# Two quantised tiles transposed by TensorE instead of by DMA, and a reordered start

## The edit

Tiles x0 and x1 are transposed by TensorE with a bfloat16 identity into two PSUM banks, which ScalarE copies to `qxT`; the other x tiles still go by DMA. VectorE does the steps of the two quantisation scales ahead of the gate's total, and x0's constants are made by `exponents` on VectorE instead of by `magnitudes` on ScalarE. The unit w4, w5 comes before x2, x3 and its shift is done by GpSimd; GpSimd makes gate remainder 0 before x1's shift. TensorE takes the second piece of the gate before the transpose of the gate's total.

```diff
--- before.py
+++ after.py
@@ -96,6 +96,7 @@
         wlo = sb("wlo", [P, KT, G], F16)
         z2_split = gate_sb[:, 0:2, :].bitcast(F16).rearrange("p s (h d) -> p s h d", h=2)
         ident = sb("ident", [P, P], F32)
+        ident_bf = sb("ident_bf", [P, P], BF16)
         stats = sb("stats", [P, NT, 6], F32)
         mv = sb("mv", [P, NT, 2], F32)
         mv2_stats = sb("mv2_stats", [P, 2, 6], F32)
@@ -128,6 +129,7 @@
         prod = ps("prod", [P, BANK], F32)
         spread_banks = [prod[:, 0:P], scores[0][:, NC * BANK - P:NC * BANK]]
         trans = ps("trans", [P, BANK], F32)
+        qx_banks = [bank[:, 0:D // 2].bitcast(BF16) for bank in (prod, trans)]
 
 
         x_in = [sem(f"x_in{i}") for i in range(len(X_PIECES))]
@@ -139,6 +141,7 @@
         gss_zeroed = sem("gss_zeroed")
         ident_zeroed = sem("ident_zeroed")
         ident_done = sem("ident_done")
+        ident_bf_done = sem("ident_bf_done")
 
         st_done = sem("st_done")
         mv_done = sem("mv_done")
@@ -193,6 +196,8 @@
         quant_pool = sem("quant_pool")
 
         qx_landed = [sem(f"qx_landed{i}") for i in range(TB)]
+        qx_T = sem("qx_T")
+        qxT_done = sem("qxT_done")
         prod_done = sem("prod_done")
         xm_done = sem("xm_done")
         masked = [sem(f"masked{b}") for b in range(B)]
@@ -219,14 +224,16 @@
 
 
 
-        UNITS = [("x", 0, 1), ("w", 0, 2), ("w", 2, 2), ("x", 1, 1), ("x", 2, 2), ("w", 4, 2), ("w", 6, 2), ("x", 4, 2),
+        UNITS = [("x", 0, 1), ("w", 0, 2), ("w", 2, 2), ("x", 1, 1), ("w", 4, 2), ("x", 2, 2), ("w", 6, 2), ("x", 4, 2),
                  ("w", 8, 2), ("x", 6, 2), ("w", 10, 2), ("x", 8, 2), ("x", 10, 2),
                  ("w", 12, 2), ("x", 12, 2), ("w", 14, 2), ("x", 14, 2)]
         NFIRST = 8
         X0_UNIT, X1_UNIT, DVE_UNITS = 0, 3, 3
-        BY_EXPONENT = (1, 4)
+        BY_EXPONENT = (0, 1, 5)
+        W45_UNIT = 4
+        PE_QX = 2
         PE_Z2 = 3
-        DVE_SHIFTS = [0 if u == X1_UNIT else n for u, (_, _, n) in enumerate(UNITS)]
+        DVE_SHIFTS = [0 if u in (X1_UNIT, W45_UNIT) else n for u, (_, _, n) in enumerate(UNITS)]
         POOL_SHIFTS = [n - d for (_, _, n), d in zip(UNITS, DVE_SHIFTS)]
 
         def dve_shifts(u):
@@ -266,7 +273,7 @@
 
         def qx_landings(t):
 
-            return 16 * (t // TB + 1)
+            return 16 * sum(u % TB == t % TB for u in range(PE_QX, t + 1))
 
         def ahead(n, k):
 
@@ -329,7 +336,7 @@
                 sp.dma_start(out_rows[n], x_sb[:, n, :]).then_inc(stored, 16)
 
             for u in range(NFIRST):
-                if UNITS[u][0] == "x":
+                if UNITS[u][0] == "x" and UNITS[u][1] >= PE_QX:
                     transpose_qx(u)
 
             def step(n, b, j):
@@ -357,6 +364,9 @@
             pool.wait_ge(ident_zeroed, 1)
             pool.affine_select(out=ident[:, :], in_=ident[:, :], compare_op=ALU.not_equal, fill=1.0, base=0,
                                pattern=[[-1, P]], channel_multiplier=1).then_inc(ident_done, 1)
+            pool.wait_ge(ident_done, 1)
+            pool.tensor_copy(ident_bf[:, :], ident[:, :]).then_inc(ident_bf_done, 1)
+
             def gate_rest(k):
 
                 pool.wait_ge(gate_scaled_done, k + 1)
@@ -371,7 +381,10 @@
 
                 lo, hi = DVE_SHIFTS[u], UNITS[u][2]
                 pool.wait_ge(magic_done, u + 1)
-                pool.wait_ge(xval_done, u - X1_UNIT + 1)
+                if u == W45_UNIT:
+                    pool.wait_ge(wval_done, 6)
+                else:
+                    pool.wait_ge(xval_done, 1)
                 pool.tensor_tensor(source(u, lo, hi), source(u, lo, hi), magic[:, u % MS, lo:hi, :],
                                    ALU.add).then_inc(shifted_pool, 1)
 
@@ -390,6 +403,9 @@
 
                 _, first, n = UNITS[u]
                 for t in range(first, first + n):
+                    if t - TB < PE_QX:
+                        pool.wait_ge(qx_T, t - TB + 1)
+                        continue
                     pool.wait_ge(qx_landed[t % TB], qx_landings(t - TB))
 
             def add_mask_row(t):
@@ -470,12 +486,14 @@
             add_mask(1)
             add_mask(2)
             add_mask(3)
+            pool.wait_ge(w_quantised, 2)
+            gate_rest(0)
             shift(X1_UNIT)
             quantise(X1_UNIT)
             coefficients2(0, 0)
-            gate_rest(0)
+            shift(W45_UNIT)
+            quantise(W45_UNIT)
             coefficients2(1, 1)
-            quantise(4)
             quantise(5)
             quantise(6)
             coefficients2(2, 0)
@@ -528,6 +546,11 @@
                     wait_quantised(act, u - MS)
                 act.activation(magic[:, u % MS, 0:n, :], src[:, t:t + n, :], ACT.Abs, scale=qscale[:, s:s + 1]).then_inc(abs_done, 1)
 
+            def copy_qxT(n):
+
+                act.wait_ge(qx_T, n + 1)
+                act.copy(qxT[:, n, :, :], qx_banks[n].rearrange("p (k r) -> p k r", k=KT)).then_inc(qxT_done, 1)
+
             def layernorm2(n, slot, par):
                 act.wait_ge(coef2_done, n + 1)
                 act.activation(z2[:, slot, :], x_sb[:, n, :], ACT.Identity, bias=small2[:, par, 2:3],
@@ -609,27 +632,27 @@
             for i in range(NC):
                 gate_squares(i)
             act.wait_ge(gss_done, 3)
-            act.wait_ge(scales_done, 1)
-            magnitudes(X0_UNIT)
             act.wait_ge(scales_done, 2)
             values("w", 0, 2)
+            magnitudes(2)
+            copy_qxT(0)
             act.wait_ge(gscale_done, 1)
             gate_leading(0)
-            magnitudes(2)
             values("w", 2, 2)
+            gate_copy(0)
             gate_leading(1)
-            gate_copy(0)
             magnitudes(X1_UNIT)
             values("x", 1, 1)
             gate_leading(2)
-            values("x", 2, 2)
+            magnitudes(W45_UNIT)
+            values("w", 4, 2)
             gate_leading_last()
+            copy_qxT(1)
             layernorm2(0, 0, 0)
             leading(0, 0)
-            magnitudes(5)
-            values("w", 4, 2)
+            values("x", 2, 2)
+            magnitudes(6)
             layernorm2(1, 1, 1)
-            magnitudes(6)
             values("w", 6, 2)
             act.wait_ge(gb_loaded, 16)
             act.wait_ge(bias_scale_done, 1)
@@ -851,45 +874,44 @@
             ctx_max(3)
             ctx_scale[0]()
             x_scale[1]()
-            gate_scale[0]()
             x_scale[2]()
             ctx_scale[1]()
             x_scale[3]()
             ctx_scale[2]()
             x_scale[4]()
             ctx_scale[3]()
-            gate_scale[1]()
-            ctx_scale[4]()
-            gate_scale[2]()
             dve.wait_ge(scales_done, 1)
             dve.tensor_scalar(z2[:, ZR - 1, :], z_sb[:, 0, :], qscale[:, 0:1], None, ALU.mult).then_inc(x0val_done, 1)
-            gate_scale[3]()
-            magics(X0_UNIT)
-            gate_scale[4]()
+            ctx_scale[4]()
+            exponents(X0_UNIT)
+            gate_scale[0]()
             shifts(X0_UNIT)
-            gate_scale[5]()
+            gate_scale[1]()
             dve.wait_ge(shifted_dve, 1)
             dve.tensor_tensor(qx[:, 0, :], z2[:, ZR - 1, :], magic[:, X0_UNIT, 0, :], ALU.subtract).then_inc(x0_quantised, 1)
+            gate_scale[2]()
+            gate_scale[3]()
+            gate_scale[4]()
+            gate_scale[5]()
             exponents(1)
             shifts(1)
             quantise_w(1)
             magics(2)
             shifts(2)
             quantise_w(2)
+            magics(X1_UNIT)
             dve.wait_ge(amax_floor, 2)
             dve.tensor_scalar(deq[:, :], amax[:, 0:1], 1.0 / E4M3_MAX ** 2, amax[:, 1:2],
                               ALU.mult, ALU.mult).then_inc(deq_done, 1)
             gate_rest(1)
-            magics(X1_UNIT)
             dve.wait_ge(deq_done, 1)
             row_moments(0)
+            magics(W45_UNIT)
             gate_rest(2)
             gate_rest(3)
             rest(0, 0)
             row_moments(1)
-            exponents(4)
-            shifts(4)
-            magics(5)
+            exponents(5)
             shifts(5)
             magics(6)
             shifts(6)
@@ -940,12 +962,22 @@
         @block.tensor
         def _(pe):
             def product(n, b, slot):
-                pe.wait_ge(qx_landed[slot], qx_landings(n))
+                if n < PE_QX:
+                    pe.wait_ge(qxT_done, n + 1)
+                else:
+                    pe.wait_ge(qx_landed[slot], qx_landings(n))
                 if n % TB == 0:
                     wait_quantised(pe, unit_of("w", n + TB - 1))
                 for k in range(KT):
                     last = pe.matmul(prod[:, :], qxT[:, slot, k, :], qw[:, KT * b + k, :], start=k == 0, stop=k == KT - 1)
                 last.then_inc(prod_done, 1)
+
+            def transpose_qx(n):
+
+                wait_quantised(pe, (X0_UNIT, X1_UNIT)[n])
+                for k in range(KT):
```

(8 more changed lines are left out.)

## The program it belongs to

```python
# x: (4, 512, 512), ctx: (4, 512, 512), mask: (4, 1, 512), gate_w: (1251, 512), pool: (1250, 33, 512)
def fp8_quant_dequant(x):
    amax = jnp.max(jnp.abs(x))
    scale = 448.0 / jnp.maximum(amax, 1e-12)
    q = jnp.clip(x * scale, -448.0, 448.0).astype(jnp.float8_e4m3fn)
    return q.astype(jnp.float32) / scale

def xattn(inp, weight, bias):
    return jnp.einsum('bmk,bkn->bmn', fp8_quant_dequant(inp), fp8_quant_dequant(weight)) + bias

def ffn(x, gate_w, gate_b, vector_pool):
    scores = jnp.einsum('bsh,vh->bsv', x, gate_w) + gate_b
    max_idx = jnp.argmax(scores, axis=-1)
    replacement = vector_pool[jnp.minimum(max_idx, 1249), 16]
    return jnp.where((max_idx == 1250)[..., None], x, replacement)

x = x + xattn(layernorm(x), ctx, mask)
x = x + ffn(layernorm(x), gate_w, gate_b, pool)
```

## Baseline

| what | value |
|---|---|
| time, median of 3 runs | 200.98 us (200.5 to 203.75) |
| profiled execution, its own time / its span | 202.34 us / 200.5 us |
| TensorE matmul busy | 133.3 us (66%) |
| VectorE busy | 151.3 us (75%) |
| ScalarE busy | 90.4 us (45%) |
| GpSimd busy | 116.5 us (58%) |
| TensorE busy in 40 to 50, 50 to 60, 60 to 70, 70 to 80 us | 2.35, 5.71, 8.00, 8.21 us |
| TensorE busy in 80 to 90, 90 to 100, 100 to 110, 110 to 120, 120 to 130 us | 7.34, 9.95, 7.47, 9.31, 8.50 us |
| TensorE busy in each 10 us from 130 to 190 us | 9.95 to 10.00 us |
| VectorE busy in 90 to 100, 100 to 110, 110 to 120, 120 to 130 us | 9.79, 8.13, 8.19, 9.79 us |
| granted TensorE clock in 70 to 80 us / in every other 10 us from 30 to 190 us | 0.66 / 1.00 of full speed |

### Profiler output for the unedited kernel

How to read it: one execution, slowest core, us unless ns; L and a number is a source line. 1 busy time by engine, 2 the same in 40 slices (tenths; PEclk the granted TensorE clock), 3 DMA queues, 4 the chain that set the end, 5 groups by cost and what they waited for, 6 DMA issues and landing times.

```text
span 200.5 us, 2168 instructions
## 1 busy us (share of the span) xinstructions
PE 133.3 (66%) x687; PEld 72.6 (36%) x695; DVE 151.3 (75%) x236; ACT 90.4 (45%) x123; POOL 116.5 (58%) x135
## 2 busy tenths in 40 slices
PE   0000031513659579589949989799999999999900
PEld 0000030512434323435515445354554555455500
DVE  2769896895278999469969969969996966863551
ACT  2179844795063930675465455555542144030000
POOL 2487850804074752844996996996977454444350
PEclk9999999999999967999999999999999999999985
DMA  6999998599920110312374274724723923634143
GB/s 215 325 391 387 387 388 270 94 145 199 205 42 0 35 21 0 71 42 45 81 181 107 77 163 108 180 92 88 187 70 99 251 75 87 157 90 132 52 148 105
DMA packets 33609, 29.03 MB, mean 145 GB/s; under 512 B 23259, under 2 KB 23515, under 8 KB 33598
## 3 DMA queue, kind: packets, MB, share of 16 engines
q1 hardware_dynamic: 30734, 21.56, 36.8%
q0 software_dynamic: 2864, 7.34, 16.8%
HBM read 19.19 MB, written 4.19 MB: 117 GB/s over the span
## 4 chain that ended last, share of the span: by engine, by line
PE 35%; DVE 19%; DMA 18%; SPq 10%; POOL 7%; issue 5%; ACT 5%; DVEq 0%; POOLq 0%; ACTq 0%
PE scores L960 10%; PE scores L961 10%; PE scores L962 10%; DMA gate_sb<-in_L_ffn_gate_w 7%; DMA qxT<-qx 6%; SPq L284 5%; PE prod L947 5%; DVE ctx_sb L699 4%; DVE idx L918 3%; DVE sums L912 3%; DMA z2T<-gate_sb 2%; POOL qx L387 2%; DVE x_sb L708 2%; DVE mv_stats L716 2%; DMA z<-in_L_ffn_vector_pool,pool_row 2%
## 5 line engine op out<-in xcount | busy, mean ns | idle before, releaser
L960 PE MATMUL scores<-whi,z2T 128*128 128x512 f16 (+1 forms) x192 | 66.5, 346 | 5.7 <-DMA z2T<-gate_sb 4.2
L962 PE MATMUL scores<-whi,z2T 128*128 128x512 f16 (+1 forms) x192 | 66.3, 345 | 0.0
L961 PE MATMUL scores<-wlo,z2T 128*128 128x512 f16 (+1 forms) x192 | 66.2, 345 | 0.0
L545 ACT ACTIVATE trans<-x_sb,small 128x512 f32<-128x512 f32 x13 | 10.2, 782 | 48.1 <-POOL small L439 46.1
L488 POOL DMA_INDIRECT z<-in_L_ffn_vector_pool,pool_row x16 | 20.6, 1288 | 18.2 <-DVE pool_row L920 16.9
L970 PE MATMUL scores<-ident,gate_sb 128*128 128x128 f32 (+1 forms) x40 | 9.2, 417 | 32.5 <-DMA gate_sb<-in_L_ffn_gate_w 27.0
L960 PEld LDWEIGHTS scores<-whi,z2T 128*128 128x128 f16 x192 | 18.9, 98 | 25.3 <-DMA z2T<-gate_sb 6.1
L912 DVE CUSTOM_DVE_ANT_0 sums<-scores,gb 128x1251 f32<-128x1251 f32 x15 | 21.8, 1455 | 6.1 <-PE scores L962 6.1
L961 PEld LDWEIGHTS scores<-wlo,z2T 128*128 128x128 f16 x192 | 19.0, 99 | 16.3 <-issue 0.8
L962 PEld LDWEIGHTS scores<-whi,z2T 128*128 128x128 f16 x192 | 18.9, 98 | 16.1 <-issue 1.4
L947 PE MATMUL prod<-qw,qxT 128*128 128x512 bf16 x56 | 16.2, 410 | 10.9 <-DMA qxT<-qx 7.5
(11 more groups left out here) (87 smaller groups left out, 205.5 us busy)
## 6 DMA issues: line engine op xcount, KB each, us to landing
ctx_sb<-in_ctx SPq DMA_DIRECT2D x4, 1024.0 KB, 15.3
out<-x_sb SPq DMA_DIRECT2D x15, 256.0 KB, 2.4
x_sb<-in_mask_Bx1xS_ff POOLq DMA_DIRECT2D x3, 1024.0 KB, 15.8
x_sb<-in_x SPq DMA_DIRECT2D x4, 512.0 KB, 5.3
x_sb<-in_x SPq DMA_DIRECT2D x2, 1024.0 KB, 10.3
gate_sb<-in_L_ffn_gate_w SPq DMA_DIRECT2D x2, 1024.0 KB, 14.7
gb<-in_L_ffn_gate_b SPq DMA_DIRECT2D x1, 625.5 KB, 11.9
mask_sb<-in_mask_Bx1xS_ff SPq DMA_DIRECT2D x1, 256.0 KB, 12.0
```

Source lines behind the costliest of these rows:

```text
L960: pe.matmul(dst, z2lo[:, par, k, :], whi[:, k, lo:hi], start=k == 0, stop=False)
L961: pe.matmul(dst, z2hi[:, par, k, :], wlo[:, k, lo:hi], start=False, stop=False)
L962: last = pe.matmul(dst, z2hi[:, par, k, :], whi[:, k, lo:hi], start=False, stop=k == KT - 1)
```

## Forecast, written ahead of the run

A four-engine chain bounds the first 60 us, then score matmuls, with TensorE full from 130 us; VectorE may pace the stretch between. The second step's 8 us gain, partly lost again, gave 201.0 - 7.5 = 193.5 us, range 190 to 197.5 us.

## Timing with the edit

The kernel now needs 3.9% less time.

The changed kernel took 192.82 us (median of 4 runs, 192.52 to 193.37) beside 202.37 us before (4 runs, 200.5 to 204.27). The ratio is 0.9609, 95% interval 0.9566 to 0.9652; it leaves the two disturbed (slower) runs of the kernel before out, so it is not the quotient of the two medians: beside the mean of the other two, 200.74 us, the gain is 7.9 us, by the medians 9.6 us. The profiled executions took 192.52 and 202.34 us, with spans of 190.7 and 200.5 us.

The account below looks back on a forecast made before the run.

Parts of the forecast that it names:

- This step of the prediction: Start-up: with x0 off DMA, product(0) waits only for the context tiles, about 45.5 us, 6.5 us sooner.
- the second step near 64.5 us: Tile 1's first score matmul, 72.6 us before, was expected near 64.5 us, 8 us sooner.
- The reason given: Ahead of the second step: one 3.2 us shift of two context tiles leaves VectorE, and x2, x3 go first.
- some of that: VectorE's stretch: part of the second step's 8 us is lost again, its work per step being unchanged; the sum subtracts 7.5 us.
- 8.1 to 9.9: VectorE's busy time per 10 us between start-up and 130 us; that stretch might set its own pace.
- 55.3 us: First score after z2(0) is ready near 54.5 us; 60.6 us before, so 5.3 us gained.
- the wait for the gate remainder: GpSimd makes the 2.6 us remainder ahead of x1's shift and quantisation (1.15 us each), giving x1 at 50.4 us.
- The feared loss: GpSimd's extra 2.3 us shift and its stretching of VectorE's work delay the coefficients; middle stretch keeps its dates: 199 us.

## Review

### Why the prediction was right, and which of its steps were not

The dates below are counted in two ways: from the start of the profiled span, or, where it is said so or two kernels are compared, from VectorE's last maximum over the context, which follows the loads. First search is VectorE's search for tile 0's largest score; second step is tile 1's first score matmul.

**The main cause.** The kernel is faster mainly because the first product no longer waits for x0's DMA transfer: 4.7 to 5.1 us of the 9.1 us by which the first search moved. In the kernel before, x0 was quantised at 39.6 us and its DMA transpose landed only at 52.0 us, while the context tiles were done at 46.0 us. With the transposes of x0 and x1 put back to DMA in the changed kernel, the first score came 5.1 us later, the first search too, and the kernel's ratio to before went from 0.9609 to 0.9786. With the transposes alone added to the kernel before, the first score came 4.7 us sooner and the ratio was 0.9753. This step of the prediction (the first product is freed from the transfer and then waits for the context tiles) held: it had the product at 45.5 us, and it started at 44.5 us, 0.2 us after those tiles. It held because the change also moves the scale steps: with the transposes alone the product waited 1.3 us longer than the context tiles, for the gate's transposes on TensorE. Whether x1 needed TensorE as well as x0 was not tried by itself.

**Why the transfer was slow**, which the prediction did not say: it met the three 1 MB mask transfers of GpSimd's queue, 77% of the DMA engines' time from 36 to 60 us. Without those three transfers and with x0 and x1 still going by DMA, no transfer of a quantised x tile took over 3.6 us, the first product started at 47.1 us instead of 52.0, and the ratio to before was 0.9701.

**The second part, 3.4 us.** The prediction had the second step near 64.5 us, and it came at 64.65 us. That the shift of w4 and w5 (context tiles 4 and 5) is a gain behind the first score was right. The reason given, that one such shift leaves VectorE while x2 and x3 go first, was not: the unit that goes first now is w4, w5, and which engine makes its shift did not matter. With w4 and w5 put back at their old place, they left the first score where it was and cost 3.4 us at the first search (ratio 0.9689). What was won is two overlaps of VectorE with GpSimd: in the kernel before two shifts of 1.2 us took 3.18 and 3.03 us between first score and first search, since each ended only about 1.1 us after the GpSimd instruction beside it. In the changed kernel one of them lies ahead of the first score and the other takes 1.22 us. With the shift of w4, w5 given to VectorE instead of GpSimd, still ahead of x2, x3 and in a gap before the first score in which VectorE had waited, first score to first search was the same 11.64 us and the ratio 0.9569. Hence the order did it. The 64.5 us were met in part by luck: from first score to second step the forecast had 9.2 us and the profile shows 10.4, while the first score itself came 1.0 us sooner than forecast. What held that step had changed as well: the third product, waiting for x2's transfer, and no longer VectorE.

By the Trainium skill, "SBUF — State Buffer", SBUF: two separate sides, a VectorE instruction with two inputs in SBUF and a GpSimd instruction that reads SBUF hold a shared pair of ports one after the other, for a whole instruction each. The traces agree: in the kernel before, the shift of 3.03 us (two inputs in SBUF) began at 68.89 us and ended at 71.92 us, 1.08 us after the GpSimd instruction that had begun at 68.60 us and took 2.24 us. They agree on the other side as well: VectorE's two gate remainders, which read one of their tensors from PSUM, took 2.94 us together beside GpSimd's work in the changed kernel, and one took 1.51 us with GpSimd idle in the kernel before.

**Where the parts stand.** Counted from VectorE's last context maximum, the first search moved from 44.6 to 35.5 us, 9.1 us. Adding the parts to the kernel before one after another gives: the TensorE transposes 4.7 us (39.9 us); the scale steps ahead of the gate's total, x0's constants and the gate remainder together 1.0 us (38.9 us); the place of w4 and w5 3.4 us (35.5 us). Taken out of the changed kernel, the transposes cost 5.1 us, so the sizes of the first two depend a little on the order. The scale steps and x0's constants were not tried by themselves. The earlier gate remainder was: late again, the first score came 0.8 us sooner, the first search 0.2 us later and the end of the profile, counted from the same maximum, 1.1 us later, at a ratio of 0.9638 (0.9544 to 0.9731) that does not tell the two apart.

**The step that missed.** The prediction let "some of that" be lost again in VectorE's middle stretch and wrote 7.5 us, below its own 8 us at the second step. Nothing was lost: from the first search to the end it took 124.9 us before and 124.8 us after, and 124.8 to 125.7 us in all six experiments. VectorE did not set the pace there all along: in the kernel before it was busy for 5.90 us of the 10 from 80 to 90 us, where the prediction had 8.1 to 9.9. The middle stretch runs from search to search, so what counts is the date of the first search, not of the first score: with w4 and w5 put back, the first score stood and the end moved with the search. That date moved by more (9.7 us in the two profiles, 9.1 us without the loads) than the second step's first matmul (7.9 us).

**How close the number is.** The time, 192.8 us, lies 0.7 us under the 193.5 us forecast. That comes in part from the start: the forecast subtracts 7.5 us from 201.0 us, the median then known, and with one more run the kernel before has a median of 202.4 us, from which the gain is 9.6 us; beside the mean of its two lower runs, 200.7 us, it is 7.9 us. The first score came at 54.3 us instead of 55.3 us, because the first product started 1.0 us sooner (44.5 instead of 45.5 us; 0.6 us of that are earlier loads). From first product to first score the forecast had 9.8 us, and it took 9.8 us: the wait for the gate remainder, which GpSimd makes ahead of x1, was sized well.

**The feared loss.** GpSimd's extra shift was to pile up and keep the middle stretch's old dates, for 199 us. It ran from 50.65 to 52.77 us, for the most part in a gap in which VectorE waited 2.2 us. Without it on GpSimd the first score came no sooner (24.1 us from the last context maximum instead of 23.9), so it held nobody.

### What to carry to other kernels

A small transfer on the path is not priced by its median (2.5 us here): look at which larger transfers are in flight when it starts; here leaving the large ones out and transposing on TensorE freed the path alike. Once it is free, the next chain takes over, here the gate's transposes, 1.3 us behind. Where a periodic stretch follows a start-up, find the event from which its length is constant, here the first search (within 1 us over eight kernels), and judge every change by the date of that event. Where VectorE and GpSimd both work out of SBUF, place their instructions into each other's waits rather than look at their loads alone.

### What the runs showed of the hardware that was not expected

- The granted clock was low behind some stretches in which TensorE had little to do, at dates that differ from kernel to kernel. Windows of the changed kernel, core 0 (stretch, length, busy time of PE, PEld, DVE, ACT and POOL with counts, granted clock, DMA share, GB/s):

```profile
42.00:46.00 4.00, 3.77 (x14) 2.32 (x14) 3.97 (x5) 3.97 (x5) 1.59 (x1) 1.00 1.07 183
46.00:50.00 4.00, 1.89 (x15) 1.43 (x14) 3.68 (x7) 3.15 (x5) 3.75 (x5) 0.92 1.12 205
50.00:54.00 4.00, 2.43 (x10) 1.30 (x8) 1.79 (x2) 2.58 (x4) 3.81 (x4) 0.50 1.09 200
```

  From 50 to 54 us it is 0.50 of full speed, the lower of the two levels (1.2 of 2.4 GHz), behind a window in which TensorE was busy for 1.89 us of 4. In the kernel before such a stretch lay in the second step, from 72.6 to 78 us, where matmuls started every 0.43 us instead of every 0.22 us. That did not set the end: from first search to second search it took 13.2 us there and 13.0 us in the changed kernel. In two experiments, the late gate remainder and the VectorE shift, the clock was 0.83 from 60 to 70 us against 1.00 in the changed kernel, and that distance was 13.9 us: about 0.8 us that the clock may cost, but which no run isolated. It does not follow every idle stretch: in the kernel before TensorE was busy for 0.94 us of the 4 from 46 to 50 us and 1.98 us of the next 4, and the granted clock stayed at 1.00 up to 70 us. Nor does the granted clock alone give the pace: in the changed kernel the first product took 1.72 us and the third 1.02 us for the same four matmuls, both in stretches with a granted clock of 1.00 (42 to 46 and 60 to 70 us).
- VectorE's instructions were stretched by GpSimd's not by a share but by the whole remaining length, and only some of them: shifts, magics and the first instruction of a unit (1.69 instead of 0.68 us) were, the gate remainders were not. It goes the other way as well: in the changed kernel a one-column GpSimd instruction of tile 1's coefficients, 0.26 us where no VectorE instruction held it up, took 1.12 us (57.87 to 58.99 us) beside a VectorE shift that had begun at 57.38 us and ended at 58.61 us.
